# Moving the transposes of the pooled means, the MRA products and a copy of VectorE to other places in their engines' programs

### Which function is being tuned?

```python
x1, x2, x3, x4 = jnp.split(x, 4, axis=1)                       # x: 32 x 128 x 32 x 32
xa1 = x1 * sigmoid(conv(relu(bn(conv(x1, pa_w1))), pa_w2))     # "images" below
xa2 = relu(bn(conv(x2, la_w, padding=(1, 1))))
xm = blurpool(maxpool3(x3))                                    # 11 x 11 means
gate = sigmoid(bn(xh1 + xw1 + xh2 + xw2))                      # MRA: four depthwise convs of xm
xa3 = x3 * gate[:, :, ri][:, :, :, ci]
x4p, idx1 = maxpool2x2(x4)
xg = ga12(x4p, ...)                                            # h -> a1 (5x5) -> a2 (7x7, dilated) -> ...
xa4 = maxunpool2x2(bn(xg), idx1)
out = x + conv(relu(bn(conv(concat([xa1, xa2, xa3, xa4]), mlp_w1))), mlp_w2)
```

### Which lines change?

The eight transposes of the means (`means`) come behind image 1 and not in front of it, and the two products that only kept TensorE at work (`WARM`) are dropped. The MRA parts 0 to 7 come in images 2 to 9, between an image's first and second product, and not behind images 1 to 8; the wait for the means' copy goes with the first of them. On VectorE the first chain (a1) comes ahead of the copy of the transposed means.

```diff
-            pe.wait_ge(xm_ready, 1)
-            pe.wait_ge(la_evac, 4 + B)
-            for b in range(BG):
-                ins = nc.tensor.transpose(ps[0:XM * XM, 6 + b // 4, b % 4 * P:(b % 4 + 1) * P],
-                                          xm[:, :].rearrange("p (s b) -> p b s", b=BG)[:, b, :], ident)
-            ins.then_inc(mra_full, 1)
-
-
-            for n in range(WARM):
-                mm(bank(2)[:, 0:3 * P], ident, consts[:, 0:3 * P], start=True, stop=True)
-            pe.wait_ge(mra_ready, 1)
             def next_image(b, p):
 
                 pe.wait_ge(pb_relu, b)
                 hidden_image(b)
+                if 2 <= b < 2 + DS // MRA_CH:
+                    mra_channels(b - 2)
                 pe.wait_ge(pg_sig, b)
                 conv2(b - 1, p)
 
             def mra_channels(n):
 
+                if n == 0:
+                    pe.wait_ge(mra_ready, 1)
                 pe.wait_ge(taps_ld[n % 2], 16 * (n // 2 + 1))
...
+            def means():
+
+                pe.wait_ge(xm_ready, 1)
+                pe.wait_ge(la_evac, 4 + B)
+                for b in range(BG):
+                    ins = nc.tensor.transpose(ps[0:XM * XM, 6 + b // 4, b % 4 * P:(b % 4 + 1) * P],
+                                              xm[:, :].rearrange("p (s b) -> p b s", b=BG)[:, b, :], ident)
+                ins.then_inc(mra_full, 1)
+
             for b in range(1, B):
                 if b == BG:
                     pe.wait_ge(x1_ld[1], 16 * (G - 1))
                 next_image(b, (b - 1) % 2)
-                if b <= DS // MRA_CH:
-                    mra_channels(b - 1)
+                if b == 1:
+                    means()
...
+            dve.wait_ge(h_ready, 1)
+            depthwise(v, link, a1[:, :], ha[:, :], GA_TAPS5, HQ, tap_of(GA_TAPS5, 6), gcol[:, 1:2])
             dve.wait_ge(mra_full, 1)
             v.tensor_copy(xmt.rearrange("p (g b c) -> p b g c", g=G, c=DS), ps[0:XM * XM, 6:8, :].rearrange("p k (q g c) -> p (k q) g c", q=4, g=G)).then_inc(mra_ready, 1)
 
-            dve.wait_ge(h_ready, 1)
-            depthwise(v, link, a1[:, :], ha[:, :], GA_TAPS5, HQ, tap_of(GA_TAPS5, 6), gcol[:, 1:2])
             depthwise(v, link, a2[:, :], a1[:, :], GA_TAPS7, HQ, tap_of(GA_TAPS7, 31), gcol[:, 2:3])
```

### What did one profiled run look like?

How to read it: one execution, slowest core, us unless ns; L and a number is a source line. 1 busy time by engine, 2 the same in 40 slices (tenths; PEclk the granted TensorE clock), 3 DMA queues, 4 the chain that set the end, 5 groups by cost and what they waited for, 6 DMA issues and landing times. The chain is left out here.

```text
span 2624.8 us, 53552 instructions
## 1 busy us (share of the span) xinstructions
PE 2387.4 (91%) x16482; PEld 2069.7 (79%) x16482; DVE 1724.2 (66%) x3852; ACT 1181.7 (45%) x1789; POOL 1312.7 (50%) x1195
## 2 busy tenths in 40 slices
PE   7858889899779999999999999999994999999945
PEld 2325239677569999999999999999994999999934
DVE  4457568566656776676676667667753888888833
ACT  2314587677523333333333333333332666666613
POOL 3433466477524544644555464455432666766620
PEclk9979899999979999999999999999996999999966
DMA  9847666122260000000000000000002555555458
GB/s 220 190 105 144 138 184 245 57 72 72 68 251 11 18 17 10 18 18 11 16 18 16 11 18 18 10 13 14 10 10 67 172 161 164 173 166 166 131 206 306
DMA packets 95989, 243.74 MB, mean 93 GB/s; under 512 B 22489, under 2 KB 37437, under 8 KB 95296
## 3 DMA queue, kind: packets, MB, share of 16 engines
q1 hardware_dynamic: 67904, 177.68, 23.5%
q10 hardware_dynamic: 10752, 33.04, 4.3%
q0 software_dynamic: 17280, 32.32, 3.4%
HBM read 147.49 MB, written 95.42 MB: 93 GB/s over the span
## 5 line engine op out<-in xcount | busy, mean ns | idle before, releaser
L923 ACT ACTIVATE pt<-ps 128x512 f32<-128x512 f32 x512 | 299.7, 597 | 484.5 <-PE ps L1002 470.2
L1265 PE MATMUL ps<-va,pt 128*128 128x129 f32 x4096 | 498.0, 274 | 0.0
L2079 POOL DMA_INDIRECT slots_x<-xg,sslot x248 | 246.1, 993 | 498.6 <-DVE sslot L1841 377.0
L1265 PEld LDWEIGHTS ps<-va,pt 128*128 128x128 f32 x4096 | 480.7, 191 | 3.5
L2105 POOL DMA_INDIRECT y_tok<-ye,ids x284 | 284.1, 1000 | 188.5 <-DVE ye L1920 93.0
L1777 DVE TENSOR_REDUCE nmax<-ps 128x1 f32<-128x1024 f32 x256 | 305.4, 1213 | 12.1 <-PE ps L1276 11.8
L1000 PE MATMUL ps<-qt,xt 128*128 128x256 f32 x1024 | 295.8, 289 | 1.5 <-DVE qt L1849 1.4
L1002 PE MATMUL ps<-qt,xt 128*128 128x256 f32 x1024 | 288.6, 282 | 0.0
L1001 PE MATMUL ps<-qt,xt 128*128 128x256 f32 x1024 | 288.5, 282 | 0.0
L974 ACT ACTIVATE hm<-ps,wr 128x512 f32<-128x512 f32 x284 | 193.6, 689 | 167.3 <-PE ps L1002 166.9
L1376 PE MATMUL ps<-w_sb,hm 128*128 128x128 f32 x2272 | 265.1, 275 | 0.0
(11 more groups left out here) (372 smaller groups left out, 5144.6 us busy)
## 6 DMA issues: line engine op xcount, KB each, us to landing
wr<-in_w_rows SPq DMA_DIRECT2D x71, 578.0 KB
slots_x<-blank SPq DMA_DIRECT2D x108, 216.0 KB, 2.0
xe<-slots_x SPq DMA_DIRECT2D x71, 288.0 KB
xin<-in_x SPq DMA_DIRECT2D x32, 512.0 KB, 3.3
y_tok<-zeros SPq DMA_DIRECT2D x64, 256.0 KB, 2.0
hm<-y_tok SPq DMA_DIRECT2D x32, 512.0 KB, 4.9
out<-ot ACTq DMA_DIRECT2D x32, 512.0 KB, 4.7
xc<-in_x SPq DMA_DIRECT2D x32, 256.0 KB, 8.1
```

What stands on the lines that cost most here:

```text
L923: nc.scalar.activation(pt[:, qq % 2, 2 * kp:2 * kp + 2, :], ps[:, 4 + kp % 2, :].rearrange("p (k n) -> p k n", k=2), ACT.Exp).then_inc(exp ...
L1265: ins = mm(ps[:, 6 + q % 2, 0:C + 1], pt[:, q // 2 % 2, k, q % 2 * P:(q % 2 + 1) * P], va[:, k, :], start=(k == 0), stop=(k == TILES - 1))
L2079: g.indirect_dma_start(slots_x, bass.IndirectOffsetOnAxis(sslot[:, k:k + 1], 0), rows_of(b)[:, k, :], None, bounds_check=SLOTS - 1, oob_is ...
```

### How long did it take before?

| | |
|---|---|
| time, median of 3 | 2627.24 us |
| profiled execution | 2626.89 us, span 2624.8 us |
| granted TensorE clock, mean of the span | 0.949 |
| TensorE busy over the span | 91% |
| 180 to 197 us | TensorE busy 9.06 of 17 us, granted clock 0.60, DMA share 0.01 |
| 197 to 262 us | TensorE 55.44 of 65 us, VectorE 46.74, DMA share 0.77, 144 GB/s |
| 262 to 310 us | TensorE 38.33 of 48 us, VectorE 23.62, DMA share 0.67, 142 GB/s |

### Faster or slower?

The edit hardly moved the run time (+0.33%).

The changed kernel takes 2634.02 us (median of 18 runs, 2628.95 to 2646.45) against 2625.36 us for the kernel before in the same comparison (18 runs, 2619.35 to 2635.06): ratio 1.0033, 95% interval 1.002 to 1.0046, so 8.7 us slower. The profiled execution's span is 2638.4 us against 2624.8 us, at a mean granted clock of 0.94 against 0.949.

A forecast was written before the change was run, and what follows sets the result against it. The prediction took the late MRA load stream, meeting the images at image 13's wait, as the bound: 8.9 + 2.3 - 1.4 = +9.8 us, all at the end, giving 2637 us, range 2631 to 2641.

The forecast's parts named there:

- The first MRA product at 206.5 us, 8.9 later: First layer's gate stage: 185.4 + 19.9 (chain) + 1.2 (copy) = 206.5 us, where the product began at 197.63; +8.9 us.
- The first part up to 2.3 us longer: First MRA products: TensorE idle over 10 us beforehand, so a group of 32 runs slower, up to +2.3 us more.
- The stream of loads recovers 1 to 2 us: Loads behind the first tap buffer: first loads find idle queues and recover 1 to 2 us, 1.4 in the sum.
- TensorE's stop at image 13 swallows what is gained in front of it: Image 13's wait absorbs image 1's earlier start and VectorE's first chain starting 7 us sooner.
- All of it at the end: Image 13 to the last image: the whole +9.8 us at image 13 reaches the kernel's end.
- The rival: Tap loads catch up, xc lands near 283 as before, time stays at 2627 us; within 0.2% had chance 0.12.

### Why was the prediction right?

The prediction said 2637 us, 9.8 us more than before; 2634.02 us was measured, 8.7 us more than the kernel before in the same runs. Up to the wait that it argued from, its chain of causes is the one that the trace shows, but for the reason that it gave for two terms; the sizes of three terms were off, and a stretch that it took for unchanged was not. It forecast +9.8 us at that wait and the same at the end, and the trace has +7.5 and +16.1 us in the one execution profiled. That the medians differ by 8.7 us, so near to 9.8, is in part luck.

The wait is the one of image 13. TensorE works through 31 images, and at number 13 it needs statistics ("moments") that VectorE makes behind its first mask. That mask needs a load, xc, which SyncE may issue only when TensorE has done the last of the eight MRA parts. The parts' tap matrices are loaded in turn into two buffers, each free when the part that read it is done. Times below that carry a plus sign are differences between the changed kernel and the one before, each counted from VectorE's aggregation of the statistics at the start of the stage.

**Main cause.** VectorE copies the transposed means only behind its first chain, so TensorE's first MRA product, and with it the loads that reuse the tap buffers, start later. The first part begins 7.0 us later, xc arrives 9.1 us later, and image 13's moments come 7.5 us later. With the copy alone put back ahead of the chain the changed kernel took 2625.33 us, as the kernel before (2626.37 us in the same comparison, interval of the ratio 0.9988 to 1.0016); with these lines of VectorE alone exchanged in the kernel before it took 2633.64 us. TensorE's own moves, the transposes behind image 1, the parts between an image's products and the dropped warming products, cost and gave nothing measurable together. The wait at image 13 is where the late loads reach the images: with the first mask moved behind the moments in both kernels, the xc load was still issued 7.4 us later in the changed one, but image 13 and the last image came only 3.3 us later in the traces, and the medians were 3.2 us apart (2631.28 and 2628.09 us). The 3 us that are left are the images' own delay. The times scatter too much to settle that split.

**The first MRA product at 206.5 us, 8.9 later: chain, then copy, then product.** The mechanism held and the size was too large. Counted from that aggregation, which starts 3.5 us earlier in the profiled execution of the changed kernel, the product began 7.0 us later (24.5 against 17.5). The term that was too large is the chain: 19.9 us were taken from the kernel before, 18.0 were measured. The chain's time depends on what GpSimd does beside it. Its first operation is of another kind; the other 24 are meant here. With two of GpSimd's multiplications of 2.35 us beside them, these took 19.42 us in the kernel before; with one (of 2.44 us), 17.42 after; with none, 15.45 when only VectorE's order was exchanged (GpSimd then had only its short operations for the means beside the chain, until 187 us). In the kernel before the longest of the 24 was 2.8 us, with a median of 0.59; without a multiplication beside them the longest was 0.69:

```profile
L97 DVE SCALAR_TENSOR_TENSOR a<-ha,gcol_sb,a x24: 517/594/2806, 193.1 to 212.0; 128x336 f32<-128x336 f32 x8, 128x288 f32<-128x288 f32 x4, 128x384 f32<-128x384 f32 x4, 128x392 f32<-128x392 f32 x4
```

```profile
L97 DVE SCALAR_TENSOR_TENSOR a<-ha,gcol_sb,a x24: 519/619/685, 183.4 to 198.3; 128x336 f32<-128x336 f32 x8, 128x288 f32<-128x288 f32 x4, 128x384 f32<-128x384 f32 x4, 128x392 f32<-128x392 f32 x4
```

Each row gives the shortest, median and longest of the operations in ns: first the kernel before, then the one with only VectorE's order exchanged. So each multiplication of GpSimd held one operation of VectorE up for about 2 us. The Trainium skill, "SBUF — State Buffer", section "SBUF: two separate sides", states that a VectorE operation with two SBUF inputs and a GpSimd operation that reads SBUF take a shared port pair under an exclusive lock, and that the one that comes second "fully blocks". The trace agrees for the long operations: the lengthening is 2.2 us (2.81 less 0.59) beside an operation of 2.35 us.

**The first part up to 2.3 us longer, because TensorE stood idle before it.** The size was nearly right, a little too small: 6.21 us against 3.47, at a granted clock of 0.55 from 201 to 207.3 us, after TensorE had stood for 9.0 us. That the idle time is the reason is not shown. In the changed kernel the granted clock was 0.50 already from 180 to 190 us, with TensorE busy for 9.0 of them, and an image's first product took 3.78 us ahead of the stop. With the copy put back the part took 5.90 us though TensorE did not stand for the copy. The first buffer was freed 9.7 us later than before (8.9 + 2.3 = 11.2 were predicted).

**The stream of loads recovers 1 to 2 us (1.4 in the sum), as the first loads find idle queues.** Up to image 13 2.2 us were recovered, but most of it elsewhere: +9.7 at the freed buffer, +8.6 at the last part, +9.1 where xc arrived and the first mask began (289.05 less 176.66, against 283.44 less 180.13), +7.5 at image 13. So the stream recovered 0.6, and VectorE 1.6: the first mask's eight operations took 9.1 us before, with two that ran over 2 us, and 7.6 after, with one.

**TensorE's stop at image 13 swallows what is gained in front of it.** Right. The changed kernel starts image 1 sooner and drops 2.8 us of warming products, yet TensorE's stop for VectorE's moments grew from 9.67 to 10.98 us. With the copy put back the first part began at 194.98 us instead of 197.63, but took 5.90 us, and its buffer was freed at 200.9 against 201.1. That kernel's time shows no gain (2625.33 against 2626.37 us).

**All of it at the end: nothing changes between image 13 and the last image.** By the medians, nearly: +7.5 at image 13, +8.7 at the end. By the profiled execution, no: this step failed there, with +16.1 us at the last image. The 85.5 us from image 13 to the last image were 8.5 more than before, because the granted clock stayed at 0.50 (1.2 GHz) for 29.7 us against 7.7. The prediction had taken this stretch as unchanged. The long stretch does not belong to the late copy as such. With only VectorE's order exchanged, image 13 came 10.8 us later, after a stop of 9.66 us; from 7.7 us behind it on, the granted clock was 1.00, and the last image came 8.4 us later. Keeping TensorE at work through the stop, with products that nobody reads, gave both kernels about 5 us (2621.86 before, 2628.96 after) and left 7.1 us between them (9.3 us at the last image in the traces); so the clock behind image 13 costs either kernel some microseconds, but is not what makes most of the difference. That the rest of 8.7, 1.6 us, comes from the clock is possible within the intervals and not shown.

The rival, that later products find both buffers loaded so that xc lands as early as before and the time stays at 2627 us, failed: the xc load was issued 8.6 us later, and VectorE waited for it 12.5 us instead of 9.7.

### What carries over to other kernels?

An operation of 1.2 us that feeds another engine should not be placed behind a chain of 16 to 18 us that nobody waits for soon; here that exchange alone, in the kernel before, made 2626.4 us into 2633.6. Before an engine's idle time is filled with earlier work, follow who frees the buffers of the load stream: a late first consumer shifts every load behind it, and the shift comes up again a hundred microseconds later, at another engine's wait. Moving a step that gates one wait (the first mask here) can open the next one: see what stands behind it in the same engine's program first.

### What did the runs show of the hardware?

- After a stop of 9 to 11 us TensorE's granted clock was 0.50 behind it, and how long it stayed there, with TensorE busy throughout, differed widely: 7.7 us in the kernel before, 29.7 us after, for the same products. With only VectorE's order exchanged it was at most 7.7 us, after a stop of 9.66 us. The Trainium skill, "TensorE: Matmul & The Clock Gate", section "Loop structure matters more than you think", warns that a long wait for DMA makes the following matmuls run cold; the trace agrees, with 3.78 us instead of 1.98 for an image's first product; the wait here was for VectorE, which had itself waited 12.5 us for a load.
- A stop of 4.6 us, at the gates with the first mask moved, was followed by the same: in the changed kernel the products behind it took 3.78 and 3.62 us, from 315.6 to 337.4 us, with the granted clock at 0.50 and TensorE busy throughout. In the kernel before with the same move it was 312.1 to 333.9 us.
- GpSimd's multiplications, of 2.35 to 2.44 us, each lengthened VectorE's chain by about 2.0 us, so the same 24 operations took 15.45, 17.42 or 19.42 us with none, one or two of them.
